# A two-layer graph network: the ring of gather buffers of layer 0 from six octets to nine, once its room is free

### What does this kernel compute?

```python
h = relu(layernorm(x))                                   # 6250 x 128
h = h @ W.T + b
msgs = h[src] * edge_weight[:, None]                     # 106,250 edges (6250 of them self-loops), one row of 128 each
x = x + segment_sum(msgs, dst, num_segments=6250)        # layer 0
h = relu(layernorm(x))
m = relu(concat(h[src], h[dst]) @ W1[t] + b1[t]) @ W2[t] + b2[t]   # t: type of the edge
agg = segment_sum(m, dst)
x = x + GRU(agg, h)                                      # layer 1
```

### What does the change do?

From octet 18 on the slot of an octet is its number modulo nine instead of six; slots 6 to 8 lie behind the old ring, and octet 24, the first to use them, waits until the preparation has left that room ("unpacked" at 2). Octets 18 to 23 still wait for the octet six before them, octets 24 to 26 for no sum, and from octet 27 on the wait is for octet o - 9. The landing of an octet has twelve semaphores as before; up to octet 17 each half octet has its own, and from there on both halves count on one. ScalarE and VectorE wait with the new counts. The piecewise clears cover what lies behind nine slots, the last clear the nine slots.

```diff
@@ -202,17 +202,19 @@
         g_cnt = cntb[:, 0, :]
 
         NGRP = -(-NTF // GT)
-        R0, R1 = 6, 12
+        R0, RW, R1 = 6, 9, 12
         HR = 4
         NPAIR = NCH // 2
         NOCT = NR
         F0 = HR * TO * CW
         Z0 = F0 + R0 * TO * FW
-        assert TO == 2 * GT and NCH == 2 * NPAIR and LIN + (len(TG) - 1) * 4 * D <= A0 and (NR - 1) * TO < NTF <= FT
+        ZC = F0 + RW * TO * FW
+        assert HROWS % R0 == 0 and HROWS % RW == 0 and (NR - 1) % RW == 0 and TO == 2 * GT and NCH == 2 * NPAIR and LIN + (len(TG) - 1) * 4 * D <= A0 and (NR - 1) * TO < NTF <= FT
         from_t = nodehot[0:CW, :, :, :].rearrange("p a b n -> p (a b n)")[:, 0:NOCT]
         next_t = nodehot[0:CW, :, :, :].rearrange("p a b n -> p (a b n)")[:, NOCT:2 * NOCT]
 
-        def slot0(k):
+        def slot0(o):
+            k = o % (R0 if o < HROWS else RW)
             return accs[:, F0 + k * TO * FW:F0 + (k + 1) * TO * FW].rearrange("p (t f) -> p t f", f=FW)
 
         def ones_of(k):
@@ -241,9 +243,16 @@
         hotT_i = hotT[:, :, :].rearrange("p a b -> p (a b)").bitcast(I32)
         word_t = src4_t
         EARLY = 7
+        def landed(o, h):
+            if o < HROWS:
+                return s_g0[o % R0][h]
+            if o == NR - 1 and h == 1:
+                return s_g0[R0 - 1][1]
+            return s_g0[o % RW % R0][o % RW // R0]
+
         def gathered0(o, h):
-            return 16 * sum(o_ * TO + t < NTF
-                            for o_ in range(o % R0, o + 1, R0) for t in range(h * GT, (h + 1) * GT))
+            return 16 * sum(landed(o_, h_) is landed(o, h)
+                            for o_ in range(o + 1) for h_ in range(2) for t in range(h_ * GT, (h_ + 1) * GT) if o_ * TO + t < NTF)
 
         def gathered1(g):
             return 16 * sum(g_ * GT + t < NTF for g_ in range(g % R1, g + 1, R1) for t in range(GT))
@@ -1499,8 +1508,8 @@
                 k = o * TO + t
                 if k >= NTF:
                     continue
-                eng.indirect_dma_start(slot0(o % R0)[:, t, 0:D], None, table,
-                                       bass.IndirectOffsetOnAxis(src_t[:, k:k + 1], 0)).then_inc(s_g0[o % R0][t // GT], 16)
+                eng.indirect_dma_start(slot0(o)[:, t, 0:D], None, table,
+                                       bass.IndirectOffsetOnAxis(src_t[:, k:k + 1], 0)).then_inc(landed(o, t // GT), 16)
 
         def pool_first_octet(eng):
             eng.wait_ge(s["preC"], 1)
@@ -1508,8 +1517,12 @@
 
         def f0_pool(eng):
             for o in range(1, NOCT):
-                if o >= R0:
+                if R0 <= o < HROWS + R0:
                     eng.wait_ge(s["out0"], o - R0 + 1)
+                if o == HROWS + R0:
+                    eng.wait_ge(s["unpacked"], 2)
+                if o >= HROWS + RW:
+                    eng.wait_ge(s["out0"], o - RW + 1)
                 if o == EARLY:
                     eng.wait_ge(s["tab"], 32 * len(T_PIECES))
                 if o == HROWS:
@@ -1526,7 +1539,7 @@
             var2, sq2, r2 = mv2[0:CW, :, 1], sd2[0:CW, :], rs2[0:CW, :]
 
             def hots(o):
-                cols, G0 = slice(o * TO, (o + 1) * TO), slot0(o % R0)
+                cols, G0 = slice(o * TO, (o + 1) * TO), slot0(o)
                 if o >= HR:
                     eng.wait_ge(s["out0"], o - HR + 1)
                 eng.tensor_copy(G0[:, :, D + 2 * T:FW], w2_t[:, cols, :])
@@ -1540,11 +1553,11 @@
                 b = o % 2
                 sh, va, r = e_shift[b], e_var[b], e_r[b]
                 for h in range(2):
-                    eng.wait_ge(s_g0[o % R0][h], gathered0(o, h))
+                    eng.wait_ge(landed(o, h), gathered0(o, h))
                 if o >= 2:
                     eng.wait_ge(s["dv0"], 2 * o - 2)
                 for t in range(TO):
-                    ins = eng.bn_stats(est[b][:, t, :], slot0(o % R0)[:, t, 0:D])
+                    ins = eng.bn_stats(est[b][:, t, :], slot0(o)[:, t, 0:D])
                 seq(eng, ins)
                 mean_e, m2_e, mean_o, m2_o = (est[b][:, :, i] for i in (1, 2, 4, 5))
                 eng.tensor_tensor(sh, mean_e, mean_o, ALU.add)
@@ -1694,7 +1707,7 @@
                         loop_messages(p)
 
         def f0_act(eng):
-            ZW = -(-(NPAD * T - Z0) // NUNIT)
+            ZW = -(-(NPAD * T - ZC) // NUNIT)
 
             def zero(ap):
                 eng.activation(ap, nought[0:ap.shape[0], :].to_broadcast([ap.shape[0], ap.shape[1]]), ACT.Copy).then_inc(s["zeroed"], 1)
@@ -1704,7 +1717,7 @@
                 eng.activation(e_root[o % 2], e_var[o % 2], ACT.Sqrt).then_inc(s["e_root"], 1)
 
             def weigh_early(o):
-                G0, sh, sc = slot0(o % R0), e_shift[o % 2], e_scale[o % 2]
+                G0, sh, sc = slot0(o), e_shift[o % 2], e_scale[o % 2]
                 eng.wait_ge(s["e_scale"], o + 1)
                 for t in range(TO):
                     ins = eng.activation(G0[:, t, 0:D], G0[:, t, 0:D], ACT.Relu, bias=sh[:, t:t + 1], scale=sc[:, t:t + 1])
@@ -1712,9 +1725,9 @@
                         ins.then_inc(s["dv0"], 1)
 
             def weigh(o):
-                G0 = slot0(o % R0)
+                G0 = slot0(o)
                 for h in range(2):
-                    eng.wait_ge(s_g0[o % R0][h], gathered0(o, h))
+                    eng.wait_ge(landed(o, h), gathered0(o, h))
                     for t in range(h * GT, (h + 1) * GT):
                         k, row = o * TO + t, G0[:, t, 0:D]
                         if k >= NTF:
@@ -1768,7 +1781,7 @@
                     clear_part(p)
 
             def clear_part(p):
-                part_c = accs[:, Z0 + p * ZW:min(Z0 + (p + 1) * ZW, NPAD * T)]
+                part_c = accs[:, ZC + p * ZW:min(ZC + (p + 1) * ZW, NPAD * T)]
                 eng.activation(part_c, nought[:, :].to_broadcast([P, part_c.shape[1]]), ACT.Copy)
 
             def loop_copies(p):
@@ -1830,7 +1843,7 @@
             clear_part(LASTU - 1)
             clear_part(LASTU)
             zero(accs[:, 0:F0])
-            zero(accs[:, F0:Z0])
+            zero(accs[:, F0:ZC])
             loops_out(LASTU - 2)
             for p in (LASTU - 1, LASTU):
                 loop_copies(p)
@@ -1850,7 +1863,7 @@
                 for t in range(last + 1):
                     if t % GT == 0:
                         eng.wait_ge(s["dv0"], 2 * o + 1 + t // GT)
-                    ins = eng.matmul(pb[SUM_BANK[o % len(SUM_BANK)]][0:CW, 0:FW], ones_of(o % HR)[:, t, :], slot0(o % R0)[:, t, :],
+                    ins = eng.matmul(pb[SUM_BANK[o % len(SUM_BANK)]][0:CW, 0:FW], ones_of(o % HR)[:, t, :], slot0(o)[:, t, :],
                                      start=t == 0, stop=t == last)
                 ins.then_inc(s["out0"], 1)
 
```

### Where does the old version spend its time?

The page is one execution under the profiler, slowest core; times in us unless marked ns, Lnnn a source line. Parts: engine busy times, 40 slices in busy tenths (PEclk is TensorE's granted clock), DMA queues, the critical chain, the costliest instruction groups (busy, mean ns, idle before and its releaser), DMA issues.

```text
span 2484.7 us, 25296 instructions
## 1 busy us (share of the span) xinstructions
PE 1407.6 (57%) x7170; PEld 1201.1 (48%) x7170; DVE 1028.6 (41%) x2901; ACT 566.9 (23%) x1541; POOL 1536.3 (62%) x1613
## 2 busy tenths in 40 slices
PE   0232545455454545554725667676767667766667
PEld 0232434334343434343515666675666556665656
DVE  7564333233333333334503444443434444444445
ACT  1432322323223233222321111111111111111112
POOL 7476666666666666666165666666666666666661
PEclk9665667767676667666757777777777777777778
DMA  6211222323223223323223333333333333333332
GB/s 155 75 47 50 72 83 70 88 77 88 79 70 91 74 81 86 85 79 95 67 81 98 96 93 95 104 97 96 100 97 95 97 94 104 91 100 94 98 95 61
DMA packets 192018, 217.15 MB, mean 87 GB/s; under 512 B 66434, under 2 KB 138959, under 8 KB 191373
## 3 DMA queue, kind: packets, MB, share of 16 engines
q0 software_dynamic: 51136, 104.83, 16.1%
q1 hardware_dynamic: 139493, 109.85, 15.2%
q10 hardware_dynamic: 1244, 0.79, 0.1%
HBM read 176.55 MB, written 38.75 MB: 87 GB/s over the span
## 4 chain that ended last, share of the span: by engine, by line
another core or an unknown queue 19%; PE 12%; DVE 9%; issue 9%; DVEq 1%; ACT 1%; SPq 1%; DMA 0%; ACTq 0%
PE bank L2244 4%; PE bank L2255 4%; DVE hotT L2138 2%; DVE hot L2133 2%; DVE accs L2179 2%; PE bank L2268 2%; DVE edge L2146 1%; DVEq L1000 1%; DVEq L2179 1%; DVE G L2146 1%; PE bank L2270 0%; SPq L2086 0%; DVE st L2160 0%; DVE rows L2146 0%
## 5 line engine op out<-in xcount | busy, mean ns | idle before, releaser
L1502 POOL DMA_INDIRECT accs<-h_tab,src_t x743 | 714.4, 961 | 387.7 <-issue 230.5
L1853 PE MATMUL bank<-accs 128*125 128x138 f32 x1598 | 299.5, 344 | 303.2 <-issue 235.3
L1853 PEld LDWEIGHTS bank<-accs 128*125 128x125 f32 x1598 | 274.4, 244 | 339.7 <-issue 321.8
L2244 PE MATMUL bank<-qwin,hotT 128*128 128x128 f32 x1598 | 314.4, 348 | 183.2 <-issue 112.7
L2072 POOL DMA_INDIRECT G<-p_tab,src_t x272 | 258.0, 949 | 193.4 <-issue 75.3
L2244 PEld LDWEIGHTS bank<-qwin,hotT 128*128 128x128 f32 x1598 | 272.5, 252 | 206.3 <-issue 155.2
L2072 POOL DMA_INDIRECT edge<-p_tab,src_t x271 | 256.9, 948 | 132.3 <-issue 75.6
L1532 DVE COPY accs<-edge 128x16 f32<-128x16 f32 x100 | 18.3, 183 | 530.5 <-remote 483.7
L1722 ACT ACTIVATE accs<-accs,edge 128x128 f32<-128x128 f32 x743 | 224.7, 390 | 0.0
L2133 DVE TENSOR_TENSOR hot<-bank,key_t 128x512 f32<-128x512 f32 x200 | 136.9, 684 | 115.9 <-remote 94.8
L2072 POOL DMA_INDIRECT g_more<-p_tab,src_t x128 | 122.0, 953 | 79.9 <-remote 42.7
(11 more groups left out here) (240 smaller groups left out, 2256.9 us busy)
## 6 DMA issues: line engine op xcount, KB each, us to landing
qwin<-q_tab SPq DMA_DIRECT2D x400, 64.0 KB
nodew<-key_tab SPq DMA_DIRECT2D x50, 256.0 KB
nodehot<-key_tab SPq DMA_DIRECT2D x50, 256.0 KB
accs<-h_tab,src_t POOLq DMA_INDIRECT x743
p_tab<-st SPq DMA_DIRECT2D x25, 224.0 KB
q_tab<-st SPq DMA_DIRECT2D x25, 224.0 KB
p_tab<-hot SPq DMA_DIRECT2D x25, 224.0 KB
q_tab<-hot SPq DMA_DIRECT2D x25, 224.0 KB
```

What stands on the lines that cost most here:

```text
L1502: eng.indirect_dma_start(slot0(o % R0)[:, t, 0:D], None, table, bass.IndirectOffsetOnAxis(src_t[:, k:k + 1], 0)).then_inc(s_g0[o % R0][t / ...
L1853: ins = eng.matmul(pb[SUM_BANK[o % len(SUM_BANK)]][0:CW, 0:FW], ones_of(o % HR)[:, t, :], slot0(o % R0)[:, t, :], start=t == 0, stop=t == ...
L2244: ins = eng.matmul(pb[2 + g % 2][:, t * D:(t + 1) * D], hotT[:, g % HT, t * P:(t + 1) * P], qwin[:, g % NG, t // PR, :], start=True, stop= ...
```

### What were the times without the change?

| | before |
|---|---|
| median of 3 executions | 2492.47 us (2486.91 to 2495.45) |
| profiled execution, its own time | 2486.46 us |
| span of its trace | 2484.7 us |
| granted TensorE clock, mean of the span | 0.716 |
| busy: TensorE / its weight loads | 1407.6 / 1201.1 us |
| busy: VectorE / ScalarE / GpSimd | 1028.6 / 566.9 / 1536.3 us |
| gathers of layer 0 from `h_tab` | 743, 714.4 us busy, 387.7 us idle before them |
| mean DMA traffic | 87 GB/s |

### Faster or slower?

Change in run time: +1.2%.

The kernel with the change took 2520.2 us (median of 9 executions, 2513.71 to 2525.52), the kernel before 2489.11 us (10 executions beside them): a ratio of 1.0119, 95% interval 1.0100 to 1.0137, so 31 us or 1.2% slower. The profiled execution of after took 2524.78 us.

What follows compares the result with a forecast made beforehand. The prediction took consumers standing still while GpSimd issues gathers as the bound. Saving 5.4 us of pauses but leaving 18.2 us of sums made 12.8 us longer, other terms hidden or free: 2504 us, range 2480 to 2518.

Steps and rivals of the forecast that it cites:

- The ring was full and more slots would feed nobody: Layer 0 gathers: 104.7 us of GpSimd waits on a full ring, ScalarE never waiting for a landing; more slots give consumers nothing.
- The consumers are behind because they stand still while gathers are issued: Consumers in layer 0: VectorE was released after 12.46 us, only when GpSimd had paused for 3.40 us.
- what TensorE lacks arrives only in the pause: TensorE beside layer 0 gathers: whatever it lacks comes only while GpSimd pauses, about 3.5 us after 20 us of gathers.
- The cycle of two octets and a pause: GpSimd in layer 0: 20 us of gathers plus a pause of about 3.5 us, 23.5 us whatever the ring's depth.
- The pauses saved: GpSimd running three octets further ahead, once: saves one and a half pauses, 5.4 us.
- The price of an octet left to the end: Behind the last gather: three octets more to sum, at 6.05 us from octet to octet, 18.2 us.
- the consumers get part of the time back once the gathers end: After the last gather: starved consumers recover part of their loss, octets following each other in 6.05 us.
- The longer last clear is hidden: End of layer 0: last clear grows 2.9 us, expected hidden beside layer 1's first gathers; small clears shrink as much.
- One signal for both halves of an octet: Landing signal, one for an octet: costs nothing, as both halves have long landed.
- The way to the faster side: Three more octets of gathers bridge the standstill; a third of 105 us of pauses goes, 2457 us; chance of faster 0.19.

### Why the forecast had the right side and less than half the size

**The cause of the 31 us.** The kernel was slower mainly because GpSimd, allowed to run nine octets ahead instead of six, left eight octets unsummed at its last gather instead of five, while that last gather came no earlier. From the end of the last gather to the last sum it took 64.9 us instead of 34.4 us. On a second chip, beside the kernel before on that chip and with all of the change kept but GpSimd's lead set back to six octets (it may issue an octet once the one six before it is summed), the ratio to the kernel before fell from 1.0119 to 1.0032, with five octets and 32.1 us left; with a lead of four it was 0.9997, with three octets and 17.1 us. So the lead accounts for about three quarters of the loss. A rest of about 0.3% stays with nine slots even at a lead of six, and its cause is open.

**The ring was full and more slots would feed nobody: right.** ScalarE had no idle time before it scaled gathered rows at a lead of nine, six or four octets, and GpSimd's waits on a full ring stayed (104.7 us before, 110.8 us after).

**The consumers are behind because they stand still while gathers are issued: right as far as tried.** With the gathers of layer 0 left out from octet 27 on, the consumers went from 11.7 us to 5.6 us an octet between octets 30 and 91, with the same dense work beside them. With a pause of GpSimd after every octet and the same gathers, they kept up with it and ScalarE waited 474.8 us of 700 us for landings; the sums of octets 21 and 22, 60.0 us apart in the changed kernel beside an unbroken run of gathers, were 5.0 us apart. The forecast's reading that what TensorE lacks arrives only in the pause was a little too strong: single matmuls went through during the gathers, the last of them 2.8 us apart. What it is in the issue of gathers that holds TensorE is not settled. The DMA traffic as such is an unlikely reason, as the kernel with the pauses moved the same rows at nearly the same pace; this is argued, not isolated.

**The cycle of two octets and a pause doesn't depend on the depth: right on average.** From octet 30 to octet 98 GpSimd took 11.65 us an octet with six slots and 11.77 us with nine, and 11.64 us with nine slots and a lead of four. The pauses came after one, two or three octets, most often two.

**The pauses saved: wrong.** The forecast took 5.4 us off, one and a half pauses of 3.5 us (which make 5.3), for the three octets that GpSimd gets free. It did issue octets 23 to 29 in one go, but the pause behind them was 9.42 us instead of 3.5 us:

```profile
375.61 0.95 POOL L1511 DMA_INDIRECT accs<-h_tab,src_t  x1 [0.30 <-issue]
385.98 0.95 POOL L1511 DMA_INDIRECT accs<-h_tab,src_t  x1 [9.42 <-remote]
```

From octet 18 to octet 30 GpSimd was 1.5 us quicker than before, and from octet 18 to the last gather 3.2 us slower. Those 3.2 us are no effect that one trace of each can show, since the kernel with only the signal changed took 4.3 us longer there than the kernel before, at the same time as a whole; but nothing of the 5.4 us is seen.

**The price of an octet left to the end: wrong, and the main miss.** The forecast said that three more octets would be left, and they were. It priced each at 6.05 us, the distance of two sums behind the last gather, and so the three at 18.2 us. They cost 30.5 us, 10.2 us each. The distance came from two neighbouring sums with little between them, while an octet brings along a quarter of a dense unit (a pair of chunks of nodes on its way through the dense part), whose steps wait for each other across three engines. The three octets that were moved are octets 92 to 94, and from the sum of octet 92 to that of octet 95 it took 32.2 us in the kernel before, 33.1 us in the changed one and 32.0 us in the kernel without gathers from octet 27 on. So the forecast's picture that the consumers get part of the time back once the gathers end failed for these three: they took as long beside the gathers as behind them. Why the last octets are slower than the 5.6 us that the same consumers reach in mid-layer without gathers is open.

TensorE began that stretch at the low clock: granted 0.50 from 1205 to 1215 us, that is 1.2 GHz, around the end of a wait of 12.54 us. The Trainium skill, in "TensorE: Matmul & The Clock Gate", section "What's actually happening", has 1.2 GHz as the level of an idle array; this trace agrees, with 0.50 there and 0.96 from 1225 to 1235 us. The clock is not what made the difference, as the first sum behind the last gather took 4.02 us with the change and 3.52 us before.

**The longer last clear is hidden: held in the trace.** The two clears at the end of the layer took 11.9 us of ScalarE where they had taken 9.13 us, but from the last sum to the first gather of layer 1 the kernel took 12.3 us against 14.2 us. One signal for both halves of an octet cost nothing either: alone, with six slots, it measured 0.9987 (0.9969 to 1.0004) of the kernel before.

**The sum.** The forecast was 12.8 us more and 2504 us (on the 2492.47 us of before the sum makes 2505), with a range up to 2518 us; measured were 31 us and 2520.2 us. In the profiled pair the two wrong terms are 12.3 us on the work behind the last gather and 8.6 us on GpSimd's stretch (+3.2 instead of -5.4). The way to the faster side, that three octets of gathers bridge the standstill and it ends by itself, didn't come: through 70.3 us of gathers without a break TensorE's standstill only deepened, and it worked again 9.1 us after they had ended; over the layer GpSimd's pauses added up to as much as before.

### What carries over to other kernels?

A ring that is always full tells that its consumers are behind, and more slots then only move work from beside the producer to behind it: count what is left when the producer ends, and price it by the time that those very pieces take in the trace before (32.2 us for the three octets here), not by the distance of two neighbours. That price is a ceiling where the producer holds the consumers: in mid-layer the same consumers ran twice as fast without it, at the end of the layer they did not. The mean of the work left before, 6.9 us an octet, would have fallen short too. Look at whether the consumers are slow or held: the same instructions took half the time with the gathers away. Where no consumer waits for a landing, a shorter lead is cheap to try, but here it only took back what the nine slots had cost; a lead of four with the old six slots was not run.

### What did the runs show of the hardware?

- Engines that only consume can be held by GpSimd's indirect gathers: 11.7 us an octet beside them, 5.6 us without, and in the kernel with the change a wait of TensorE of 18.50 us ended just after the last gather before a pause, one of ScalarE of 24.24 us within a microsecond of the pause's end. Beside 56 gathers without a break (306.29 to 376.56 us) TensorE ran nothing from 352.71 us on, until 385.68 us. By what they are held is open.
- A gather is over for GpSimd before its rows are there. In the kernel with the pauses the last gather of an octet ended at 807.22 us and ScalarE, which waited for the landing, began at 808.78 us:

```profile
806.28 0.94 POOL L1511 DMA_INDIRECT accs<-h_tab,src_t  x1 [0.30 <-issue]
...
808.78 2.45 ACT L1737 ACTIVATE accs<-accs,edge 128x128 f32<-128x128 f32 x8 [8.10 <-DMA accs<-h_tab,src_t]
...
809.78 0.94 POOL L1511 DMA_INDIRECT accs<-h_tab,src_t  x1 [2.56 <-issue]
```

  The Trainium skill, in "Perfetto Trace Analysis", section "DMA Instruction — SWDGE (GPSIMD)", says that the profiled end of such an instruction is the end of writing its descriptors, not of the movement; the 1.56 us here agree. GpSimd itself went on 1.00 us later still, which is why waiting for a landing costs it 2.56 us.
